# The first GEMM of a conditioned transformer block, from 96 to 84 matmuls for each pair of row tiles

## The chip, the cores and the metric

One core of a Trainium2 chip runs the whole kernel. Times are device microseconds (us) of one execution. TensorE (PE) does the matmuls, VectorE (DVE), ScalarE (ACT) and GpSimd (POOL) the elementwise work, SyncE (SP) issues DMAs. Each engine takes its instructions strictly in the order in which they are written, and waits at semaphores.

## What is computed

```python
q_emb = relu(cond @ W3 + b3)                       # one row of 1024 for each batch
v_sum = sum(x, axis=1)                             # x: 8 batches of 512 rows x 1024
y = relu(((512 * x + v_sum) * q_emb) @ W2 + b2)    # the first stage, 4096 x 1024 x 1024
scores = y @ w_router; idx = top 64 rows of each batch
# a transformer block (attention, gated FFN) on the 512 chosen rows
# its rows replace those of y, and the output is x + the result
```

All of it in float32, with two float32r parts for each operand, see below.

## The kernel before

**Products.** Every matmul operand is split in a high part (a float32r copy, made by ACT) and a low part (source minus high part, by DVE or POOL). `three` issues three matmuls for one product: high with high, high with low, low with high (lines 432 to 434).

**First stage.** A batch is 512 rows, which are four tiles `j` of 128. Its transposed input comes in eight chunks `kc` of 128x512 (`xT`, four buffers). For each chunk ACT sums the columns (`x_sums`, L874), DVE adds the sum and multiplies by `q_emb` (`x_chunks`, L1395), ACT makes the high part (L883), DVE the low part (L1400). PE computes a tile in `y_tile`: 8 chunks x 2 column halves x 3 = 48 matmuls of 128x512, that is 96 for two tiles. DVE evicts the two PSUM banks and adds the bias (L1415), ACT applies relu in place (L887) and stores the tile to an internal DRAM tensor (L889), DVE forms the router's score (L1420), POOL adds the tile to the rows of x (`x_plus_y`, L1246), which SP had loaded, and SP stores the sum to the output. The matmuls of batch 0 run chunk by chunk as the weights arrive (`first_batch`); the loops over the other batches are written out by hand in `windows`, on each engine.

**Router.** For two batches at a time (pass `k` = 0 to 3), PE transposes the scores (`score_rows`), DVE does eight rounds of max and replace (`top_rounds`, L1434 and L1436) and a scan (`top_ranks`, L1443), PE spreads the ranks to 128 partitions (`spread_ranks`, L496), DVE makes indices (`top_index`, L1450), POOL gathers the rows (`gather`, L1262). ACT and DVE normalise them (`routed`), PE transposes (`routed_T`), DVE and ACT split them. Passes 0 to 2 lie inside the first stage; pass 3 lies under the V projection.

**V projection.** `v_part` is 6 matmuls of one row tile and one chunk; its weights are split by ACT (L866) and POOL (L1239). The attention and the FFN follow. The FFN already uses Strassen's scheme in Winograd's form on its weights.

Of the kernel before, what the change touches and what calls it, by code (L numbers as in the profile page):

```python
# [24 lines left out]
P = 128  # L25
# [15 lines left out]
W_V = KC  # L41
# [17 lines left out]
N_CONSTS = Z_YBASE + ST  # L59
# [16 lines left out]
def build(nc, x_t, x_rows, cond_t, w3, wstream, cols, rows, shape_consts, angles, out):  # L76
# [12 lines left out]
    with ctx:  # L89
# [65 lines left out]
        xx = skib(64, 128).rearrange("p (b k q n) -> p b k q n", b=2, k=KC, q=2)  # L155
        hT = skib(64, 96).rearrange("p (k q n) -> p k q n", k=KC, q=2)
# [13 lines left out]
        sc = small[:, 80:88].rearrange("p (j b) -> p j b", b=2)  # L170
# [10 lines left out]
        def sem(name):  # L181
# [113 lines left out]

        block = ctx.enter_context(nc.Block())
# [3 lines left out]
        def _(sp):  # L300
# [23 lines left out]
            sp.dma_start(consts[:], shape_consts).then_inc(d_consts, 16)  # L324
            sp.dma_start(bias_row, rows[0:1, :].broadcast_to([P, D])).then_inc(d_bias, 16)
            sp.dma_start(wr_row, rows[1:2, :].broadcast_to([P, D])).then_inc(d_wr, 16)
            for kc in range(4):
                load_xT(1, kc)
            for j in range(TT):

                if j < 3:
                    sp.wait_ge(w_lo, 6 + j)
                load_x(0, j)

            def store(b, j):
                t = b * TT + j
                sp.wait_ge(out_row, t + 1)
                sp.dma_start(out[bass.ds(t * P, P), :], xrow[:, j, :]).then_inc(d_out[j], 16)

            def window(b):  # L340


                known = isinstance(b, int)
                for j in range(TT):
                    ahead = b + 1 + j // 2
                    if not known or ahead < BATCH:
                        for kc in range((2 * j + 4) % KC, (2 * j + 4) % KC + 2):
                            load_xT(ahead, kc)
                    if j > 0:
                        store(b, j - 1)  # L350
                    elif not known or b > 0:
                        store(b - 1, TT - 1)
                    if j < 2 and (not known or b > 0):
                        sp.wait_ge(d_out[j + 2], 16 * b)
                        load_x(b, j + 2)
                    if j >= 2 and (not known or b < BATCH - 1):
                        sp.wait_ge(d_out[j - 2], 16 * b + 16)
                        load_x(b + 1, j - 2)

            window(0)  # L360
            with sp.Fori(1, BATCH - 2) as b:
                window(b)
            window(BATCH - 2)

            sp.wait_ge(x_lo, BATCH * KC)
            for kc in range(5):
                load_w(W_V + kc, raw_wv[kc], d_w8[kc])
            window(BATCH - 1)
            for kc in range(5, KC):
                sp.wait_ge(w_lo, W_V + kc - 4)  # L370
                load_w(W_V + kc, raw_wv[kc - 5], d_w8[kc])
            store(BATCH - 1, TT - 1)
            sp.wait_ge(y_biased, BATCH * TT)
            sp.dma_start(bias_row, rows[2:3, :].broadcast_to([P, D])).then_inc(d_bias, 16)

            for u in range(3):
                sp.wait_ge(w_lo, W_V + 5 + u + 1)
                load_w(W_QK + u, raw[:, u, :], d_raw3[u])
# [16 lines left out]
            def load_gu(t):  # L395

                slot = (t - 1) % 2
                if t == 1:
                    sp.wait_ge(w_hi, W_FIRST)
                    sp.wait_ge(w_lo, W_FIRST)  # L400
                elif t == 2:
                    sp.wait_ge(mix_lo, 4)
# [10 lines left out]
            for s in range(2):  # L413
                if s == 0:
                    sp.wait_ge(c_used, 1)
                load_w(W_DOWN + s, down_raw[:, s, :], d_dn[s])
# [12 lines left out]
        def _(pe):  # L429
# [15 lines left out]
            def y_chunk(p, kc, j, banks):  # L445

                xk = [xx[:, p, kc, q, j * P:(j + 1) * P] for q in range(2)]
                for half in range(2):
                    cut = slice(half * 512, half * 512 + 512)
                    last = three(bank(banks + half), xk, (w8[:, kc, 0, cut], w8[:, kc, 1, cut]), kc == 0, kc == KC - 1)  # L450
                return last

            def first_batch():

                pe.wait_ge(d_cond, 16)
                q_emb(0)
                for kc in range(KC):
                    if kc < KC - 1:
                        q_emb(kc + 1)
                    pe.wait_ge(x_lo, kc + 1)  # L460
                    pe.wait_ge(w_lo, kc + 1)
                    for j in range(TT - 1):
                        last = y_chunk(0, kc, j, 2 * j)
                        if kc == KC - 1:
                            last.then_inc(y_mm, 1)
# [1469 lines left out]
```

## Time and profile before

| | us |
|---|---|
| median of 3 runs (lowest to highest) | 1268.47 (1267.95 to 1269.28) |
| the profiled execution | 1268.64 |
| its span, first to last instruction | 1266.4 |
| PE, DVE, ACT, POOL busy in the span | 1234.0, 886.0, 506.7, 462.5 |

The profiled execution's time is its span and 2.2 us around it, and it is 0.17 above the median. Matmuls overlap in the records, so the distance between their starts, not their durations, tells what one costs. In the rows below a time in square brackets is how long the engine sat idle before the instruction, with what ended it.

### The profile page before, as it was taken

The numbers are of one execution on the slowest core, as the hardware profiler recorded it, in microseconds if no ns is written. First come the engines' busy times: TensorE is split into PE (matmuls) and PEld (weight loads), VectorE is DVE, ScalarE is ACT, GpSimd is POOL, SyncE is SP. The second block draws the span as 40 slices with busy tenths as digits, with TensorE's granted clock in tenths as the row PEclk, the third lists the DMA queues.
The fourth block names the chain that finished last, engine by engine and source line by source line (L and its number), as shares of the span: only waits on it lengthen the run. The fifth ranks groups of instructions, "written<-read, shape, count | busy, mean of one in ns | idle before, by whom it ended". The sixth has DMA issues, their size and how long they took to land.

```text
span 1266.4 us, 18880 instructions
## 1 busy us (share of the span) xinstructions
PE 1234.0 (97%) x6960; PEld 1075.5 (85%) x6960; DVE 886.0 (70%) x1117; ACT 506.7 (40%) x823; POOL 462.5 (37%) x202
## 2 busy tenths in 40 slices
PE   7989999999999999999989999999999999999998
PEld 6868888888887888888868879999999999888886
DVE  3686775867768477777784569999888888544443
ACT  3443333242233144544453245555455555422220
POOL 3333333233348243343444443232222222544442
PEclk9999999999999999999999999999999999999999
DMA  8576455565644111111113243315232240342231
GB/s 283 187 236 217 165 199 199 178 209 198 233 174 167 54 54 64 50 50 66 50 50 117 100 166 134 134 67 200 76 126 113 89 152 16 109 159 97 99 99 66
DMA packets 50127, 164.72 MB, mean 130 GB/s; under 512 B 5392, under 2 KB 5520, under 8 KB 50064
## 3 DMA queue, kind: packets, MB, share of 16 engines
q1 hardware_dynamic: 41856, 133.96, 30.8%
q10 hardware_dynamic: 5712, 20.97, 4.2%
q0 software_dynamic: 2496, 8.91, 2.1%
q8 instruction: 43, 0.70, 0.2%
q14 instruction: 20, 0.16, 0.0%
HBM read 126.08 MB, written 37.75 MB: 129 GB/s over the span
## 4 chain that ended last, share of the span: by engine, by line
PE 84%; DVE 10%; issue 3%; ACT 2%; DMA 0%; ACTq 0%; SPq 0%; DVEq 0%; POOLq 0%; POOL 0%
PE psum L432 28%; PE psum L434 27%; PE psum L433 27%; PE psum L595 1%; DVE plain L1555 1%; DVE split L1784 1%; DVE split L1583 1%; DVE plain L1567 1%; ACT split L991 1%; DVE plain L1395 0%; DVE plain L1436 0%; DVE plain L1415 0%; DVE split L1400 0%; DMA plain<-wstream 0%; DVE small L1434 0%
## 5 line engine op out<-in xcount | busy, mean ns | idle before, releaser
L432 PE MATMUL psum<-split 128*128 128x512 f32 (+3 forms) x1936 | 660.5, 341 | 14.4 <-DVE plain L1415 4.8
L434 PE MATMUL psum<-split 128*128 128x512 f32 (+3 forms) x1936 | 649.6, 336 | 0.0
L433 PE MATMUL psum<-split 128*128 128x512 f32 (+3 forms) x1936 | 649.4, 335 | 0.0
L432 PEld LDWEIGHTS psum<-split 128*128 128x128 f32 x1936 | 368.5, 190 | 62.1 <-issue 10.6
L434 PEld LDWEIGHTS psum<-split 128*128 128x128 f32 x1936 | 368.3, 190 | 37.4
L433 PEld LDWEIGHTS psum<-split 128*128 128x128 f32 x1936 | 368.9, 191 | 33.1
L1239 POOL TENSOR_TENSOR split<-plain,split 128x1024 fp32r<-128x1024 f32 x60 | 148.2, 2479 | 109.6 <-ACT split L866 61.3
L1246 POOL TENSOR_TENSOR plain<-plain 128x1024 f32<-128x1024 f32 x32 | 109.2, 3411 | 214.2 <-ACT plain L887 206.7
L1354 POOL TENSOR_TENSOR split<-ffn_raw,split 128x1024 fp32r<-128x1024 f32 x30 | 76.0, 2534 | 233.8 <-ACT split L1140 233.8
L1822 DVE TENSOR_TENSOR m_parts<-plain,m_parts 128x512 fp32r<-128x512 f32 x32 | 68.6, 2150 | 84.6 <-ACT m_parts L1169 84.6
L1364 POOL TENSOR_TENSOR split<-down_raw,split 128x1024 fp32r<-128x1024 f32 x32 | 77.7, 2429 | 87.2 <-ACT split L1178 87.2
L1140 ACT ACTIVATE split<-ffn_raw 128x1024 fp32r<-128x1024 f32 x75 | 79.1, 1056 | 59.2 <-DVE ffn_raw L1778 42.4
L432 PE MATMUL psum<-split,m_parts 128*128 128x512 f32 x256 | 99.7, 389 | 0.3 <-DVE m_parts L1822 0.3
L433 PE MATMUL psum<-split,m_parts 128*128 128x512 f32 x256 | 99.6, 389 | 0.0
L434 PE MATMUL psum<-split,m_parts 128*128 128x512 f32 x256 | 99.6, 389 | 0.0
L887 ACT ACTIVATE plain<-plain 128x1024 f32<-128x1024 f32 x32 | 33.9, 1061 | 148.8 <-DVE plain L1415 148.8
L1395 DVE TENSOR_SCALAR plain<-plain,small 128x512 f32<-128x512 f32 x64 | 78.4, 1259 | 5.4 <-ACT plain L874 5.1
L1178 ACT ACTIVATE split<-down_raw 128x1024 fp32r<-128x1024 f32 x32 | 33.8, 1060 | 108.5 <-PE psum L434 99.5
L1420 DVE SCALAR_TENSOR_TENSOR plain<-plain 128x1024 bf16<-128x1024 f32 x32 | 41.4, 1294 | 36.1 <-ACT plain L887 36.1
L1784 DVE TENSOR_TENSOR split<-ffn_sum,split 128x1024 fp32r<-128x1024 f32 x30 | 56.8, 1893 | 12.2 <-ACT split L1140 12.1
L883 ACT ACTIVATE split<-plain 128x512 fp32r<-128x512 f32 x64 | 37.4, 625 | 69.0 <-DVE plain L1395 68.9
L1784 DVE TENSOR_TENSOR split<-ffn_raw,split 128x1024 fp32r<-128x1024 f32 x45 | 54.7, 1222 | 14.8 <-ACT split L1140 14.8
(135 smaller groups left out, 1290.1 us busy)
## 6 DMA issues: line engine op xcount, KB each, us to landing
plain<-wstream SPq DMA_DIRECT2D x60, 512.0 KB, 3.5
ffn_raw<-wstream SPq DMA_DIRECT2D x30, 1024.0 KB, 6.7
plain<-x_t SPq DMA_DIRECT2D x64, 256.0 KB, 2.7
plain<-x_rows SPq DMA_DIRECT2D x32, 512.0 KB, 5.2
out<-plain SPq DMA_DIRECT2D x32, 512.0 KB, 4.1
down_raw<-wstream SPq DMA_DIRECT2D x32, 512.0 KB, 3.4
y_middle<-plain ACTq DMA_DIRECT2D x16, 512.0 KB, 2.7
y_first<-plain ACTq DMA_DIRECT2D x8, 512.0 KB, 5.8
```

What stands on the lines that cost most here:

```text
L432: nc.tensor.matmul(out_ap, w_hl[0], x_hl[0], start=start, stop=False, skip_group_check=True)
L433: nc.tensor.matmul(out_ap, w_hl[0], x_hl[1], start=False, stop=False, skip_group_check=True)
L434: return nc.tensor.matmul(out_ap, w_hl[1], x_hl[0], start=False, stop=stop, skip_group_check=True)
L1140: nc.scalar.activation(ring[:, c % 4, 0], combo_source(t, k), ACT.Copy).then_inc(c_hi, 1)
L1239: nc.gpsimd.tensor_tensor(dst_slot[:, 1, :], src, as_f32(dst_slot[:, 0, :]), ALU.subtract).then_inc(w_lo, 1)
L1246: nc.gpsimd.tensor_tensor(xrow[:, j, :], xrow[:, j, :], y[:, j % 2, :], ALU.add).then_inc(out_row, 1)
L1354: nc.gpsimd.tensor_tensor(ring[:, c % 4, 1], combo_source(t, k), as_f32(ring[:, c % 4, 0]), ALU.subtract).then_inc(c_lo_pool, 1)
L1364: nc.gpsimd.tensor_tensor(ring[:, slot, 1].rearrange("p x n -> p (x n)"), down_raw[:, s % 2, :], as_f32(ring[:, slot, 0].rearrange("p x n ...
L1395: nc.vector.tensor_scalar(xT[:, kc % 4, :], xT[:, kc % 4, :], vs[:, p, kc:kc + 1], qe[:, kc, bass.ds(b, 1)], ALU.add, ALU.mult).then_inc(x ...
L1420: nc.vector.scalar_tensor_tensor(junk[:, 0:D], y[:, j % 2, :], 1.0, wr_row, ALU.mult, ALU.mult, accum_out=sc[:, j, p:p + 1]).then_inc(y_sc ...
L1784: nc.vector.tensor_tensor(ring[:, c % 4, 1], combo_source(t, k), as_f32(ring[:, c % 4, 0]), ALU.subtract).then_inc(c_lo, 1)
L1822: nc.vector.tensor_tensor(m_parts[:, s, 1, :], row(m, f), as_f32(m_parts[:, s, 0, :]), ALU.subtract).then_inc(m_lo, 1)
```

## The change

Batch 0 stays plain. The other seven batches are 14 pairs `Pn` of row tiles. A pair's product with W2 (1024 x 1024) is computed by the same seven-product scheme: the pair's input is four quarters (side x half of the columns), the weights are four blocks of 512 x 512. Each product is 4 chunks x 3 = 12 matmuls, so a pair takes 7 x 12 = 84.

- Weight combinations T1, T3, T2, T4 are made once, in batch 0 (`combo_sum`, `combo_hi`, `combo_lo`).
- For each pair DVE makes four sums (`sum_s1` to `sum_s4`) and seven low parts (`part_lo`), ACT seven high parts (`part_hi`), in a ring of eight slots. The scaling of x (`x_mods`) moves to ACT, with `x_means` on DVE.
- A pair's results go through three accumulating banks (0 to 2 or 3 to 5) and bank 6. ACT copies partial results out (`copy_c` for V, `copy_a` for C11, `copy_b`), DVE adds banks (`y_v`, `y_11`, `y_rest`). Product 4 waits for `y_v`, product 6 for `y_11` of its own pair, because they write on top of the bank that was read.
- The bias comes by a matmul of four partitions for batch 0 and pairs 0 and 1; from pair 2 on ACT copies it into PSUM (`seed`) before the pair.
- x goes to the output by a DRAM to DRAM copy (`copy_x`); POOL's addition becomes a DMA that accumulates into the output.
- The router has two passes, for batches 0 to 5 (six partitions) and 6 and 7.
- V's low parts move from POOL to DVE (`wv_low`).

The core of the diff, as it reads after the change:

```python
def product(Pn, i):                                   # PE
    c = 3 * (Pn % 2)
    b = (c, c + 1, c + 2, 6, c + 1, c, c + 2)[i]
    pe.wait_ge(x_lo, KC + PRODUCTS * Pn + i + 1)
...
    if i == 0 and Pn > 1:  pe.wait_ge(y_part, 4 * (Pn - 2) + 3)
    if i == 3 and Pn > 0:  pe.wait_ge(y_copy, 3 * (Pn - 1) + 2)
    if i == 4:             pe.wait_ge(y_part, 4 * Pn + 1)      # y_v(Pn)
    if i == 6:             pe.wait_ge(y_part, 4 * Pn + 2)      # y_11(Pn)
    if i in (0, 2) and Pn >= PLAIN:
        pe.wait_ge(y_seed, 2 * (Pn - PLAIN) + (1 if i == 0 else 2))
...
for Pn in range(PAIRS):                               # PE; PAIRS = 14
    for i in range(PRODUCTS):
        product(Pn, i)
        if Pn == PAIRS - 4 and i == 4:          score_rows(0)
        if Pn == PAIRS - 2 and i in (1, 3, 5):  spread_ranks((i - 1) // 2)
        if Pn == PAIRS - 1 and i in (1, 3, 5):  routed_T((i - 1) // 2)

for Pn in range(PAIRS - 1):                           # ACT
    b, odd = Pn // 2 + 1, Pn % 2 == 1
    more = b + 1 < BATCH
    if Pn > 0: copy_b(Pn - 1)
    if odd:
        if more: x_sums(b + 1, (6, 7)); x_mods(b + 1, range(4, KC))
        copy_c(Pn)
    part_hi(Pn + 1, 0); part_hi(Pn + 1, 1)
    if not odd and Pn > 0: copy_c(Pn)
    if Pn > 0: y_out(Pn - 1)                          # 2 x relu, 2 x store
    if Pn >= PLAIN: seed(Pn + 1)                      # 2 copies into PSUM
    part_hi(Pn + 1, 2); part_hi(Pn + 1, 3)
    copy_a(Pn)
    part_hi(Pn + 1, 4)
    if not odd and more: x_sums(b + 1, range(4))
    part_hi(Pn + 1, 5)
    if not odd and more: x_mods(b + 1, (0, 1))
    part_hi(Pn + 1, 6)
    if Pn == PLAIN - 1: seed(PLAIN)
    if not odd and more: x_mods(b + 1, (2, 3)); x_sums(b + 1, (4, 5))

for Pn in range(PAIRS - 1):                           # DVE
    b, Q, odd = Pn // 2 + 1, Pn + 1, Pn % 2 == 1
    top_now = Pn == PAIRS - 3
    if odd:
        y_rest(Pn - 1)
        if b + 1 < BATCH: x_means(b + 1, 1)
        sum_s1(Q); y_v(Pn)
    else:
        sum_s1(Q)
        if Pn > 0: y_rest(Pn - 1)
    part_lo(Q, 0); sum_s3(Q)
    part_lo(Q, 1); sum_s2(Q)                          # round 2 before part_lo(Q, 1) if top_now
    if not odd and Pn > 0: y_v(Pn)
    part_lo(Q, 2)                                     # round 3 before it if top_now
    if Pn == PAIRS - 2: top_index(0, 2 + 2 * Pn)
    score(2 + 2 * Pn)
    sum_s4(Q); part_lo(Q, 3)                          # round 4 before sum_s4 if top_now
    if top_now: y_11(Pn); score(3 + 2 * Pn)           # and round 5
    else:       score(3 + 2 * Pn); y_11(Pn)
    part_lo(Q, 4)
    if not odd and b + 1 < BATCH: x_means(b + 1, 0)
    if Pn == PAIRS - 2: top_index(1, 4 + 2 * Pn)
    part_lo(Q, 5); part_lo(Q, 6)                      # rounds 6, 7, top_ranks(0) if top_now
    if Pn == PLAIN - 1: bias_rows()
    if Pn == PAIRS - 2: top_index(2, 4 + 2 * Pn)      # rounds 0, 1 at Pn == PAIRS - 4
# then, for the last pair
routed_norm(0); routed_score(0, 2 * PAIRS); y_rest(PAIRS - 2); routed_full(0); y_v(PAIRS - 1)
routed_norm(1); routed_low(0); wv_low(0); wv_low(1); routed_full(1); y_11(PAIRS - 1)
routed_norm(2); wv_low(2); score(2 * PAIRS); routed_low(1); wv_low(3); routed_full(2)
...
top_ranks(1); routed_score(1, ...); routed_score(2, ...); top_index(ST - 1, BATCH * TT)

def copy_c(Pn):                                       # ACT; copy_a waits x_used for 4, copy_b for 7
    act.wait_ge(x_used, PRODUCTS * Pn + 2)
    s = 4 + 2 * Pn
    act.wait_ge(y_score, s - 2)
    for u in (s, s + 1):
        act.wait_ge(d_y[u % 4], 16 * (u // 4))
        act.wait_ge(d_out[u % 4], 16 * (u // 4))
    nc.scalar.activation(z_tile(s + 1)[:, 512:D], bank(3 * (Pn % 2)), ACT.Copy).then_inc(y_copy, 1)

def x_plus_y(s):                                      # POOL
    pool.wait_ge(y_relu, s + 1)
    pool.wait_ge(d_x[b % 4], 32 * (b // 4) + 32)
    pool.dma_start(out[...], z_tile(s), accum_op=ALU.add).then_inc(d_out[s % 4], 16)

def spread_ranks(k):                                  # PE; one bank for k = 0, 1, 2
    pe.wait_ge(top_rank, 1 if k < 3 else 2)
    if k != 3: after(pe, idx_f, k)
...
```

`part_hi(Q, i)` and `part_lo(Q, i)` read the sums for i = 0 (S1), 1 (S3), 5 (S4), 6 (S2), and `sum_s1` of an even `Q` waits for the whole batch's `x_mods`. `part_hi` of a slot waits until the product eight slots back is done.

## Rows read from the trace of the kernel before

**Rows 1.** The page's head.
```profile
span 1266.4 us, 18880 instructions
```
**Rows 2.** The page's part 4, the chain that ended last, by engine.
```profile
PE 84%; DVE 10%; issue 3%; ACT 2%; DMA 0%; ACTq 0%; SPq 0%; DVEq 0%; POOLq 0%; POOL 0%
```
**Rows 3.** Timeline of DVE, evictions of tiles (start us, duration us).
```profile
92.49 1.22 DVE L1415 TENSOR_TENSOR plain<-psum,plain 128x1024 f32<-128x1024 f32 x1 [0.58 <-PE psum L434]
103.37 1.23 DVE L1415 TENSOR_TENSOR plain<-psum,plain 128x1024 f32<-128x1024 f32 x1 [2.78 <-PE psum L434]
...
181.27 1.22 DVE L1415 TENSOR_TENSOR plain<-psum,plain 128x1024 f32<-128x1024 f32 x1 [0.62 <-PE psum L434]
```
**Rows 4.** Timeline of PE: two idle times, and V's first matmul.
```profile
69.05 0.79 PE L432 MATMUL psum<-split 128*128 128x512 f32 x1 [4.81 <-DVE plain L1415]
...
383.66 0.48 PE L432 MATMUL psum<-split 128*128 128x512 f32 x1
...
756.05 1.09 PE L737 MATMUL psum<-consts,plain 128*128 128x128 f32 x8 [2.72 <-DVE plain L1696]
```
**Rows 5.** Windows of 2 us: busy by engine, granted clock (PEclk), DMA share, GB/s.
```profile
68.00:70.00 2.00, 0.95 (x2) 0.83 (x3) 0.99 (x1) 0.97 (x1) 0.00 (x0) 0.64 0.82 260
70.00:72.00 2.00, 2.00 (x6) 1.55 (x5) 1.88 (x3) 1.45 (x5) 1.84 (x1) 0.51 1.02 274
...
756.00:758.00 2.00, 1.86 (x14) 1.65 (x15) 2.00 (x2) 0.00 (x0) 0.00 (x0) 1.00 0.68 236
```
**Rows 6.** The chain in order of time, a matmul of 128x512.
```profile
320.12 0.23 PE psum L432
```
**Rows 7.** Groups by line and shape, 100 to 320 us (busy, mean ns).
```profile
L1400 DVE TENSOR_TENSOR split<-plain,split 128x512 fp32r<-128x512 f32 x39 | 25.3, 689 | 4.9 <-ACT split L883 4.9
L1420 DVE SCALAR_TENSOR_TENSOR plain<-plain 128x1024 bf16<-128x1024 f32 x20 | 24.5, 1226 | 22.5 <-ACT plain L887 22.5
L1415 DVE TENSOR_TENSOR plain<-psum,plain 128x1024 f32<-128x1024 f32 x20 | 24.3, 1214 | 26.6 <-PE psum L434 26.6
L883 ACT ACTIVATE split<-plain 128x512 fp32r<-128x512 f32 x38 | 21.9, 624 | 32.1 <-DVE plain L1395 32.1
L887 ACT ACTIVATE plain<-plain 128x1024 f32<-128x1024 f32 x20 | 21.2, 1060 | 102.0 <-DVE plain L1415 102.0
```
**Rows 8.** The same view, 560 to 950 us: ACT copies from PSUM.
```profile
L1163 ACT ACTIVATE gu_sb<-psum 128x1024 f32<-128x1024 f32 x8 | 8.2, 1028 | 6.7 <-PE psum L434 6.7
L1154 ACT ACTIVATE gu_sb<-psum 128x512 f32<-128x512 f32 x8 | 4.8, 596 | 0.9
```
**Rows 9.** Timeline around one relu with its store (ACTq: DMA issue by ACT).
```profile
228.38 1.06 ACT L887 ACTIVATE plain<-plain 128x1024 f32<-128x1024 f32 x1 [6.90 <-DVE plain L1415]
229.47 1.23 DVE L1420 SCALAR_TENSOR_TENSOR plain<-plain 128x1024 bf16<-128x1024 f32 x1 [1.13 <-ACT plain L887]
...
229.60 0.34 ACTq L889 DMA_DIRECT2D y_middle<-plain  x1
230.13 0.63 ACT L874 ACTIVATE plain<-plain 128x512 bf16<-128x512 f32 x1 [0.69 <-ACT plain L887]
...
230.88 0.63 ACT L874 ACTIVATE plain<-plain 128x512 bf16<-128x512 f32 x1
```
**Rows 10.** Timeline of DVE, two successive router rounds.
```profile
236.87 0.68 DVE L1434 MAX8 small<-plain 2x8 f32<-2x512 f32 x1 [0.15 <-DVE plain L1436]
...
238.58 0.68 DVE L1434 MAX8 small<-plain 2x8 f32<-2x512 f32 x1
```
**Rows 11.** Timeline of DVE, end of the last router pass.
```profile
408.83 1.21 DVE L1443 TENSOR_TENSOR_SCAN plain<-plain 2x512 f32<-2x512 f32 x1
411.26 0.75 DVE L1450 TENSOR_SCALAR_CACHE_REDUCE plain<-psum,consts 128x512 bf16<-128x512 f32 x1 [1.22 <-PE psum L496]
```
**Rows 12.** The page's part 6 and the DMA view, whole span (median us to landing).
```profile
plain<-x_rows SPq DMA_DIRECT2D x32, 512.0 KB, 5.2
...
plain<-y_middle,idx POOLq DMA_INDIRECT x4, 5.3
```

More of the change, by code:

```diff
@@ L340, in window @@
[L340 to L358, printed above, removed]
@@ L443, in q_emb, with y_chunk, bias @@
                 last.then_inc(qe_mm, 1)
[L445 to L451, printed above, removed]
+            FIRST_HALF = (W_B11, W_B21)
+            SECOND_HALF = (W_BT, W_B22)
+            def y_chunk(kc, j, banks):
+                xk = [x0[:, j, kc, q, :] for q in range(2)]
+                for half, side in enumerate((FIRST_HALF, SECOND_HALF)):
+                    wt = side[kc // 4]
+                    three(bank(banks + half), xk, (wt[:, kc % 4, 0, :], wt[:, kc % 4, 1, :]), kc == 0, False)
+            def bias(b, sel, start, stop):
+                return nc.tensor.matmul(bank(b), bias_sel[:, sel, :], bias_r, start=start, stop=stop, skip_group_check=True)
             def first_batch():
@@ new lines, in _ @@
+            routed(0)
+            copy_b(PAIRS - 2)
+            y_out(PAIRS - 2)
+            copy_c(PAIRS - 1)
+            routed(1)
+            routed_split(0)
+            wv_part(0)
+            wv_part(1)
+            copy_a(PAIRS - 1)
+            routed(2)
+            wv_part(2)
+            routed_split(1)
+            wv_part(3)
+            wv_part(4)
+            copy_b(PAIRS - 1)
+            routed_split(2)
+            y_out(PAIRS - 1)
+            wv_part(5)
+            wv_part(6)
@@ L1524, in _ @@
[L1524 to L1536 removed]
+                x_first(kc)
+                if kc == 3:
+                    combo_sum(0)
@@ new lines, in _ @@
+            combo_sum(7)
+            x_means(1, 1)
+            x_mods(1, range(4, KC))
+            dve.wait_ge(d_wr, 16)
+            sum_s1(0)
+            part_lo(0, 0)
+            sum_s3(0)
+            part_lo(0, 1)
+            sum_s2(0)
+            part_lo(0, 2)
+            score(0)
+            sum_s4(0)
+            part_lo(0, 3)
+            part_lo(0, 4)
+            score(1)
+            part_lo(0, 5)
+            combo_lo(6)
+            combo_lo(7)
+            y_v(0)
+            part_lo(0, 6)
@@ new lines, in _ @@
+            routed_full(1)
+            y_11(PAIRS - 1)
+            routed_norm(2)
+            wv_low(2)
+            score(2 * PAIRS)
+            routed_low(1)
+            wv_low(3)
+            routed_full(2)
+            y_rest(PAIRS - 1)
+            wv_low(4)
+            routed_low(2)
+            for u in range(1, 4):
+                score(2 * PAIRS + u)
+            wv_low(5)
+            def v_out(i, banks):
+                dve.wait_ge(d_bias, 80)
+                if i in (1, 2):
+                    for s in (2, 3):
+                        dve.wait_ge(d_y[s], 16 * BATCH)
+                        dve.wait_ge(d_out[s], 16 * BATCH)
+                nc.vector.tensor_tensor(V[:, V_HOME[i], :], pair(banks), bias_row, ALU.add).then_inc(v_sb, 1)
```

1024 lines of the change are left out of this document (697 added, 327 removed).

## The prediction

> **What bounds the kernel now.** I read the page's head and the chain that ended last first: of a span of 1266.4 us [rows 1] the chain lies on PE for 84%, on DVE for 10 [rows 2]. So matmuls taken away count, unless what feeds them becomes late. Next the timeline of the evictions: one tile comes 10.88 after the other (92.49, 103.37), and eight tiles take 88.78 (92.49 to 181.27) [rows 3]. Eight times 10.88 is 87.0; the other 1.7 are one router pass on PE. Forty-eight matmuls in 10.88 are 0.227 each, which is also the distance that the chain shows [rows 6]. So batches 1 to 7 run at PE's pace, whatever DVE and ACT do behind it, with one hole: PE stands still for 4.81 before 69.05, when batch 1 waits for an eviction [rows 4]. Last the durations on DVE and ACT, since the change turns their slack into work.
>
> **What PE saves at most.** Fourteen pairs times 12 matmuls times 0.227 are 38.1. Added are 8 matmuls for the bias of batch 0 and 2 each for pairs 0 and 1: 12 x 0.227 = 2.7. The hole of 4.8 goes, with the 1.5 that follow it: the granted clock was 0.64 and 0.51 of full, so 1.2 GHz, from some time before 69.05 until about 72 [rows 5]. With nothing late, 38.1 + 6.3 - 2.7 - about 1 for the router's late end is 41 off, 1228. That is the low bound.
>
> **What an odd or even pair costs on DVE and ACT.** Prices: a DVE operation of 128x512 0.69, of 128x1024 1.22, a score 1.31 with reading its accumulator; an ACT copy of 128x512 0.63, relu 1.06 [rows 7]; from PSUM 0.60 and 1.03 [rows 8]; a column sum 0.75 (230.13 to 230.88); a store costs ACT 0.69 until the next instruction [rows 9], of two stores the first is issued under the second relu, so two relus and two stores take 2.7. An independent instruction starts 0.1 before the end of the one before it; a handover between engines takes 0.04 (relu's end at 229.44, the score at 229.47 [rows 9]). Seeds into PSUM and ACT's scaling of x are not in the trace: between 0.60 (copy out of PSUM) and 0.63 (copy in SBUF), 0.55 and 0.65 as far bounds; I take 0.6. Sums: DVE 7 x 0.69 + 4 x 0.69 + 2 x 1.31 + 3 x 0.69 + 1.22 = 13.5 a pair, ACT 16 to 17. A pair on PE is 84 x 0.227 = 19.04. Neither engine is full, but both take their work in order, so I lay out one pair, from its first matmul. Product i starts at 2.72 i and its end is seen 0.2 late.
>
> *Even pair.* ACT copy_b 0.24 to 1.27; DVE y_rest to 3.11, low part 0 and S3 to 4.33; ACT high part 1 to 5.00; copy_c to 6.28 (after product 1); DVE y_v to 7.0, needed at 10.9. ACT y_out to 8.88, two seeds to 9.9, high part 2 to 10.5. Behind it on DVE stand low part 2 (11.2), a score (12.5), S4 (13.2), low part 3 (13.8), a score (15.0), y_11 (15.7). Product 6 wants y_11 at 16.3: 0.6 to spare. ACT then has six column sums and four scalings of the next batch among its high parts, one of which waits for x_means behind y_11, and ends at 20.6, 1.6 into the odd pair.
>
> *Odd pair.* copy_b 1.6 to 2.6, y_rest to 4.5, x_means, ACT's four scalings to 6.8, S1 to 7.5, y_v to 8.1 (in time), high 0, low 0, S3 to 9.5, high 1 to 10.2, y_out to 12.8, seeds to 13.8, high 2 to 14.4, low 2 15.1, score 16.4, S4 17.1, low 3 17.7, score 18.9, y_11 19.6. Product 6 waits 3.3. What is behind it is not late: the ring is a pair ahead. An odd pair takes 22.35, two pairs 41.4, where before a batch took 44.4 (half of 88.78). Of 6.0 saved on matmuls and the router, half goes into this wait.
>
> **The ends of the stage.** Batch 0 ended at 69.05 - 4.81 = 64.24 [rows 4], and 8 bias matmuls make that 66.05. DVE owes eight weight sums and low parts of 1.22 before (20 us); most lie beside PE's first tiles, the first low part is there at about 64, so pair 0 starts in time, but the last two combinations push its y_11 to 86.7 for 82.8: 3.9 of waiting. Pair 1 has no seeds, waits 2.5; pair 2's first seed waits for bias_rows, 0.5. Pairs 0 and 1 have 86 matmuls, 19.5. Pair 10: score_rows waits 1.4 for a score and costs 0.5: 21.0. Pair 11: six router rounds of 1.71 each [rows 10] stand on DVE, y_11 ahead of a score: wait 2.9, pair 22.0, and DVE ends the scan 7.5 into pair 12. There spread_ranks(0) waits until 7.6, spread_ranks(1) from 13.8 to 18.1 for top_index(0), which stands behind low part 2 and with it behind ACT's y_out and seeds; spread_ranks(2) another 0.6: pair 12 28.0. Its idle 4.3 lies between 2.72, after which the clock was 1.00, and 4.81, after which it was not [rows 4, 5]: 0, or 1.5 as above; I take half, 0.8. Pair 13 with three routed_T (1.1 each) and waits of 2.5, 1.0 and 1.4 for norms: 27.0. V's first matmul waits 2.3 for routed_full(2), behind a score and low parts on DVE.
>
> Sum: 66.05 + 23.4 + 22.0 + 0.5 + 4 x 41.4 + 21.0 + 22.0 + 28.8 + 27.0 + 2.3 = 378.6, before 383.66 [rows 4]: 5.1 earlier. Before, the last ranks' index instruction came at 411.26, 1.2 after the scan's end (408.83 + 1.21) [rows 11]. Now eight rounds start later behind three scores and V's low parts (1.1 more from V's start), and top_index(3) stands behind two routed scores, 2.6 instead of 1.2: 1.4. PE has no slack there in this reckoning. 5.1 - 1.1 - 1.4 = 2.6 off. What follows is unchanged. 1268.64 - 2.6 = 1266.0 for a profiled execution; that one was 0.17 over the median, so 1265.9.
>
> **Edits costed at nothing.** POOL's additions (109 us of its time) were off the path. copy_x on SP queues behind x_t loads that wait for low parts of the pair; a tile's copy is needed a pair later. The accumulating DMA is not in the trace. copy_c two pairs on waits for it, some 15 after it is issued. Bounds: a gather from POOL's queue 5.3, a load of the same rows 5.2 [rows 12], both in turn 10.5. Hidden, 4.5 to spare. By the Trainium skill, Collectives: The Full Stack, "The bandwidth ceiling: the fold count and why AG ≠ RS ≠ AR", a DMA that adds reads two sources and moves half as much in the same time; that doubles 5 to about 10, and no row of this trace has such a DMA.
>
> **The rivals.**
> 1. *ACT and DVE keep up.* If ACT's backlog of 1.6 is worked off and handovers are shorter, y_11 is early enough. For: each engine is under 17 of 19. Against: the laid out chain has 16 links in series. Gives back 4 x 3.3 + 2.9 + 2.5 + 3.9 = 22.5: 1243; down to 1228 with the router's waits too.
> 2. *The clock falls in the waits (the other side).* Place: the idle of product 6 in pairs 0, 3, 5, 7, 9, 11, of 2.9 to 3.9. For: after 4.81 idle it was at 1.2 GHz [rows 5]. Against: after 2.72 it was not [rows 4, 5]. Price 1.5 each, 9 in all: 1275. It decides from the fourth such pair on. The Trainium skill, TensorE: Matmul & The Clock Gate, "Why this matters for your kernels", warns of idle gaps between bursts for this reason. By that rule, what saved 12 matmuls loses part of its worth at every such wait; the trace agrees at 69.05.
> 3. *The even pairs miss too.* They have 0.6 to spare; 1 us more on DVE's chain costs 0.4 on each even pair and 1 on each odd: 8, 1274.
> 4. *The accumulating DMA is later than 15.* At 20 copy_c stands 5 late in six even pairs: 30, 1296. That the DMAs are not faster than POOL's adding is then all the change did.
>
> **How the numbers follow.** Forecast 0.40, its own range 1259 to 1272; rival 1 0.28, rival 2 0.14, rival 3 0.11, rival 4 0.07. The range 1243 to 1281 leaves out rival 4 and the lower half of rival 1. 0.2% of 1268 is 2.5, about what a measurement can tell from no change. Faster by more: half of the forecast's chance, all of rival 1, little of 2 and 3: 0.51. Within: 0.18. Slower: 0.31.
>
> **What would show it.** First matmul of pair 0 near 66; pairs of 84 matmuls 0.227 apart; PE idle of about 3 ahead of product 6 in odd pairs only, released by the add of bank c + 2 into C11 (y_11), granted clock 1.00 after it; 41.4 from even pair to even pair; pair 12 of 28 with waits at spread_ranks; V's first matmul at about 379. Two pairs near 38 make me wrong towards rival 1; a clock of half after short waits towards rival 2; copy_c released by a DMA towards rival 4.

## The result, and the profile after

The changed kernel takes 1277.26 us (median of 8 runs, 1274.91 to 1284.24) against 1268.97 for the kernel before (8 runs, 1267.95 to 1269.31): a ratio of 1.008, 95% interval 1.0055 to 1.0105. It is slower by 8.3 us where 2.6 off were forecast. Its 8 runs lie at two levels, five from 1274.9 to 1278.2 with a mean granted clock of 0.981 to 0.983, three from 1283.5 to 1284.2 with 0.975 to 0.977; the profile is of an execution at the upper level (1283.7, span 1281.9). Every run of before had 0.995 to 0.998.

That clock is the first thing to see. One minus the mean clock, times the span, is 0.003 x 1266.4 = 3.8 us before and 0.023 x 1281.9 = 29.5 after (some of it while PE was idle, which costs nothing). Between the two levels it is some 9, and their times lie some 8 apart. The page's head, its parts 1 and 4, and the group of part 5 that carries product 6:

```profile
span 1281.9 us, 18381 instructions
...
PE 1224.2 (95%) x6796; PEld 1059.1 (83%) x6796; DVE 880.3 (69%) x1182; ACT 613.1 (48%) x996; POOL 364.4 (28%) x198
...
PE 53%; DVE 11%; issue 3%; ACT 1%; ACTq 0%; DVEq 0%; POOLq 0%; POOL 0%
...
L521 PE MATMUL psum<-w_t,x_ring 128*128 128x512 f32 x168 | 72.9, 434 | 22.0 <-DVE plain L1785 21.9
```

The work moved as the change says: PE's busy time is down by only 9.8 of the 38.1 that were taken away, although 168 matmuls are gone, and 22 us of idle time stand before one group, that of product 6, released by L1785, which is `y_11`. The timeline of PE shows each of those waits (and three others on the way):

```profile
50.75 0.47 PE L521 MATMUL psum<-w_b,x_ring 128*128 128x512 f32 x1 [1.83 <-DVE bias_rs L1705]
...
116.92 0.77 PE L521 MATMUL psum<-w_t,x_ring 128*128 128x512 f32 x1 [4.93 <-DVE plain L1785]
161.48 0.77 PE L521 MATMUL psum<-w_t,x_ring 128*128 128x512 f32 x1 [3.32 <-DVE plain L1785]
206.25 0.76 PE L521 MATMUL psum<-w_t,x_ring 128*128 128x512 f32 x1 [3.60 <-DVE plain L1785]
206.81 0.63 PE L522 MATMUL psum<-w_t,x_ring 128*128 128x512 f32 x1
207.24 0.63 PE L523 MATMUL psum<-w_t,x_ring 128*128 128x512 f32 x1
...
340.49 0.47 PE L521 MATMUL psum<-w_t,x_ring 128*128 128x512 f32 x1 [3.11 <-DVE plain L1785]
...
395.32 0.47 PE L521 MATMUL psum<-split 128*128 128x512 f32 x1 [0.74 <-issue]
...
422.02 1.12 PE L638 MATMUL psum<-plain,consts 2*128 2x512 f32 x2 [2.81 <-DVE plain L1831]
```

The waits of pairs 3 to 9 are 3.3 to 3.6, close to the forecast 3.3. But the matmuls behind them come 0.43 apart (206.81, 207.24), not 0.227. Windows of 2 us (busy of PE, PEld, DVE, ACT, POOL, then granted clock, DMA share, GB/s), of the startup and of pair 5's product 6, say why:

```profile
48.00:50.00 2.00, 0.92 (x5) 0.42 (x3) 1.89 (x4) 0.00 (x1) 0.00 (x0) 1.00 0.17 30
50.00:52.00 2.00, 1.25 (x5) 1.01 (x6) 2.00 (x3) 0.23 (x1) 0.00 (x0) 0.86 0.90 305
52.00:54.00 2.00, 2.00 (x5) 0.83 (x3) 2.00 (x2) 1.92 (x3) 0.00 (x0) 0.50 0.84 246
...
204.00:206.00 2.00, 0.00 (x0) 0.00 (x0) 2.00 (x4) 0.99 (x2) 0.00 (x0) 0.76 1.05 238
206.00:208.00 2.00, 1.75 (x4) 1.49 (x5) 1.91 (x4) 0.00 (x0) 0.00 (x0) 0.50 0.96 190
208.00:210.00 2.00, 2.00 (x6) 1.52 (x5) 0.69 (x1) 0.00 (x0) 0.00 (x0) 0.50 0.00 0
210.00:212.00 2.00, 2.00 (x7) 1.54 (x6) 0.00 (x0) 0.25 (x1) 0.00 (x0) 0.53 0.00 0
212.00:214.00 2.00, 2.00 (x11) 1.60 (x9) 1.19 (x2) 1.29 (x2) 0.00 (x0) 1.00 0.00 0
```

The clock fell to half (1.2 GHz) inside the idle time and came back only when product 6 was over: 12 matmuls, each 0.43 - 0.227 later, are 2.4 us on top of the wait. The eviction of pair 3 (`copy_b`) and that of pair 5 give the period, and that of pair 11 the end of its stretch in the table below:

```profile
166.98 1.02 ACT L1100 ACTIVATE plain<-psum 128x1024 f32<-128x1024 f32 x1 [6.76 <-PE psum L523]
...
211.75 1.03 ACT L1100 ACTIVATE plain<-psum 128x1024 f32<-128x1024 f32 x1 [6.75 <-PE psum L523]
...
345.06 1.03 ACT L1100 ACTIVATE plain<-psum 128x1024 f32<-128x1024 f32 x1 [4.68 <-PE psum L523]
```

Two pairs take 44.77, no less than a batch of before (44.4). The profiled execution against the forecast of 1266.0 for it, stretch by stretch (pairs 0, 1 and 2 by their first product's first matmul at 73.96, 94.72 and 122.18, later ones by `copy_b` less 0.24):

| stretch | forecast | measured | off |
|---|---|---|---|
| to pair 0's first matmul | 66.05 | 73.96 | +7.9 |
| pair 0 | 23.4 | 20.8 | -2.6 |
| pair 1, and the first seed | 22.5 | 27.5 | +5.0 |
| pairs 2 to 9 | 165.6 | 178.1 | +12.5 |
| pairs 10 and 11 | 43.0 | 44.5 | +1.5 |
| pairs 12 and 13, wait before V | 58.1 | 50.5 | -7.6 |
| V's first matmul to the last index | 30.1 | 29.4 | -0.7 |
| index to the end | 855.1 | 857.2 | +2.1 |
| sum | | | +18.1 |

Around the span lie 1.8 now and 2.2 before, which makes it 17.7 for the execution.

### The profile page after: what moved, and what is told of

It reads as the page before. It is cut to its first block, busy times and chain, and to the rows that moved or that the text cites. A ratio compares the mean times of both kernels' runs of the same rounds, so it can differ in the third digit from the quotient of the medians.

```text
span 1281.9 us, 18381 instructions
## 1 busy us (share of the span) xinstructions
PE 1224.2 (95%) x6796; PEld 1059.1 (83%) x6796; DVE 880.3 (69%) x1182; ACT 613.1 (48%) x996; POOL 364.4 (28%) x198
## 4 chain that ended last, share of the span: by engine, by line
PE 53%; DVE 11%; issue 3%; ACT 1%; ACTq 0%; DVEq 0%; POOLq 0%; POOL 0%
PE psum L521 17%; PE psum L523 17%; PE psum L522 17%; DVE split L2293 2%; PE psum L738 1%; DVE plain L2064 1%; DVE split L2092 1%; DVE plain L2076 1%; DVE ffn_sum L2281 1%; ACT split L1270 1%; DVE ffn_sum L2271 0%; DVE plain L1822 0%; DVE small L1820 0%; DVE split L2215 0%; DVE plain L2257 0%
## 5 line engine op out<-in xcount | busy, mean ns | idle before, releaser
L521 PE MATMUL psum<-split 128*128 128x256 f32 (+2 forms) x1424 | 458.3, 322 | 8.9 <-DVE split L2092 2.4
L523 PE MATMUL psum<-split 128*128 128x256 f32 (+2 forms) x1424 | 449.8, 316 | 0.0
L522 PE MATMUL psum<-split 128*128 128x256 f32 (+2 forms) x1424 | 449.3, 315 | 0.0
L521 PEld LDWEIGHTS psum<-split 128*128 128x128 f32 x1424 | 271.8, 191 | 33.8 <-issue 10.3
L523 PEld LDWEIGHTS psum<-split 128*128 128x128 f32 x1424 | 271.6, 191 | 17.0
L522 PEld LDWEIGHTS psum<-split 128*128 128x128 f32 x1424 | 272.1, 191 | 13.6
L1518 POOL TENSOR_TENSOR split<-plain,split 128x1024 fp32r<-128x1024 f32 x44 | 108.2, 2464 | 104.7 <-ACT split L1009 56.8
L1526 POOL DMA_DIRECT2D out<-plain x32 | 27.8, 881 | 303.1 <-ACT plain L1109 275.8
L1772 DVE TENSOR_TENSOR x_ring<-plain,x_ring 128x512 fp32r<-128x512 f32 x98 | 66.4, 687 | 59.1 <-ACT x_ring L1048 58.4
L521 PE MATMUL psum<-w_t,x_ring 128*128 128x512 f32 x168 | 72.9, 434 | 22.0 <-DVE plain L1785 21.9
L521 PE MATMUL psum<-w_b,x_ring 128*128 128x512 f32 x216 | 87.7, 406 | 3.6 <-DVE bias_rs L1705 1.8
L523 PE MATMUL psum<-w_b,x_ring 128*128 128x512 f32 x216 | 85.9, 398 | 0.0
L522 PE MATMUL psum<-w_b,x_ring 128*128 128x512 f32 x216 | 85.8, 397 | 0.0
L1048 ACT ACTIVATE x_ring<-plain 128x512 fp32r<-128x512 f32 x98 | 58.9, 622 | 55.7 <-DVE plain L1758 26.7
```

Source lines behind the costliest of these rows:

```text
L521: nc.tensor.matmul(out_ap, w_hl[0], x_hl[0], start=start, stop=False, skip_group_check=True)
L522: nc.tensor.matmul(out_ap, w_hl[0], x_hl[1], start=False, stop=False, skip_group_check=True)
L523: return nc.tensor.matmul(out_ap, w_hl[1], x_hl[0], start=False, stop=stop, skip_group_check=True)
L1048: nc.scalar.activation(part_slot(n)[:, :, 0, :], part_source(Q, i), ACT.Copy).then_inc(x_hi, 1)
L1518: nc.gpsimd.tensor_tensor(dst_slot[:, 1, :], src, as_f32(dst_slot[:, 0, :]), ALU.subtract).then_inc(w_lo, 1)
L1526: pool.dma_start(out[bass.ds((b * TT + j) * P, P), :], z_tile(s), accum_op=ALU.add).then_inc(d_out[s % 4], 16)
```

## The experiments

All are edits of the changed kernel and ran beside the kernel before (medians 1269.05 beside experiments 1, 3, 5 and 6, 1268.86 beside 2, 4, 7 and 8, 1268.81 beside 9 and 10). None changes what is computed.

**1. Dummy matmuls ahead of the wait.** Only the clock is touched: twelve matmuls into an unused bank fill the idle time ahead of product 6 in odd pairs up to 9.

```diff
+                if i == 6 and Pn % 2 == 1 and Pn < PAIRS - 4:
+                    for _ in range(12):
+                        nc.tensor.matmul(bank(7), W_B22[:, 0, 0, 0:P], W_B22[:, 1, 0, :], ...)
                 if i == 6:
                     pe.wait_ge(y_part, 4 * Pn + 2)
```

> The changed kernel with 12 matmuls of 128x512 into the unused bank 7 ahead of product 6's wait in pairs 1, 3, 5, 7 and 9. They compute nothing that is used and take 12 x 0.227 = 2.7 us, less than the wait of 3.1 to 4.9 in which they stand, so y_11 releases product 6 when it did. Theory A (the clock is half of the loss): PE is never idle long enough, product 6 runs at full clock, and its 12 matmuls take 2.7 instead of 5.1: 5 x 2.4 = 12 us off the profiled 1283.7, 1272; less off the median of 1277, since the clock did not fall equally in all runs. Theory B (the waits alone set the time, the low clock lies beside other work): no change, 1277.

1270.4 (12 runs, 1268.4 to 1276.4), ratio to before 1.0017 (1.0006 to 1.0028). `y_11` comes at most 0.1 earlier in the pair, and the matmuls behind it are at full clock:

```profile
198.42 0.50 PE L521 MATMUL psum<-w_t,x_ring 128*128 128x512 f32 x1 [0.79 <-DVE plain L1789]
...
198.00:200.00 2.00, 1.58 (x7) 1.31 (x8) 2.00 (x4) 0.00 (x0) 0.00 (x0) 1.00 1.04 207
200.00:202.00 2.00, 2.00 (x11) 1.65 (x10) 0.87 (x2) 0.52 (x1) 0.00 (x0) 1.00 0.02 2
```

Two pairs take 41.6 to 42.1, close to the forecast's 41.4. 60 matmuls of pure waste made the kernel 6.9 us faster by the medians; so the half clock is the main part of the loss of 8.3, and the wait itself was priced right. From profile to profile it is 13.4, of which 10.9 lie in pairs 2 to 9; in this execution the clock also held at pair 11, where no dummies stand and PE idled for 3.11.

**2. Four dummies.** The same with `range(4)`, which leaves some 2.3 to 2.6 of idle time.

> As with 12 matmuls ahead of product 6's wait, but 4: idle time of PE is 3.3 - 0.9 = 2.4 instead of 3.3 in pairs 3 to 9. Before, PE was idle for 2.72 and kept its clock. Theory A (it is the length of the idle time): the clock holds after pairs 3 to 9 as it did with 12, 1270 to 1272. Theory B (the clock needs more work than that): it falls as in the changed kernel, 1277.

1270.29 (10 runs, 1268.8 to 1276.9), 1.0022 (1.0008 to 1.0036): as good as twelve by the median. In the profile the clock held after 2.60 and 2.32 (198.91, 240.53) and fell after 2.32 in pairs 3 and 9, here the latter:

```profile
282.18 0.50 PE L521 MATMUL psum<-w_t,x_ring 128*128 128x512 f32 x1 [2.32 <-DVE plain L1789]
...
240.00:242.00 2.00, 1.47 (x6) 1.23 (x7) 2.00 (x4) 0.00 (x0) 0.00 (x0) 1.00 1.11 221
242.00:244.00 2.00, 2.00 (x10) 1.63 (x10) 0.97 (x2) 0.37 (x1) 0.00 (x0) 1.00 0.09 18
282.00:284.00 2.00, 1.82 (x6) 1.51 (x7) 1.93 (x4) 0.00 (x0) 0.00 (x0) 0.78 0.96 190
```

The same length of idle time went both ways in one execution: at 2.3 us these runs do not tell which it will be, and that fits a spread of 8 us between runs of one kernel.

**3. y_11 ahead of one score.** The pair's second score goes behind `y_11`.

```diff
+                y_11(Pn)
+                score(3 + 2 * Pn)
...
-                    score(3 + 2 * Pn)
-                    y_11(Pn)
```

> The changed kernel with y_11 ahead of the second score in every pair, as pair 11 already has it. A score is 1.3 us of DVE. Theory A: the waits of odd pairs shrink from 3.3 to 2.0, and as PE was idle for 2.72 in the kernel before without its clock falling, the clock holds: (1.3 + 2.4) x 5 = 18 off the profiled 1283.7, 1265 to 1266. Theory B: 1.3 x 5 = 6.5 off, 1271. Theory C (score and y_11 are not what releases product 6, it is ACT's copy_a): no change.

1267.89 (11 runs, 1265.9 to 1270.8), 0.9992 (0.9983 to 1.0001). The waits are 2.2 to 2.5 in pairs 3 to 9, about 1.2 less, and the clock held in three of the four: at 2.17 it fell in pair 3 and held in pair 9. The change with one score moved is no slower than the kernel before.

**4. y_11 ahead of both scores.**

```diff
+                sum_s4(Q)
+                part_lo(Q, 3)
+                y_11(Pn)
                 score(2 + 2 * Pn)
...
-                sum_s4(Q)
-                part_lo(Q, 3)
+                score(3 + 2 * Pn)
...
-                    score(3 + 2 * Pn)
-                    y_11(Pn)
```

> The changed kernel with y_11 ahead of both scores in DVE's list (low part 2, S4, low part 3, y_11, then the two scores). Two scores are 2.6 us. In the run with y_11 ahead of one score the odd waits were 2.2 to 2.5 and the clock held in most of them. Theory A (links in series): odd waits of 0.8 to 1.1, pairs of pairs 39.3 apart, 6 us less than that run's 1267.9: 1262. Theory B (the scores, now later, hold up copy_c of a later pair through y_score, or something else takes their place): no gain over 1267.9.

1264.56 (5 runs, 1260.1 to 1265.5), 0.9957 (0.9939 to 0.9975). Product 6 waits 1.2 to 1.5, at full clock; two pairs take 39.6 to 39.9. New at pair 2: PE waits 2.58 for its first seed, which waits for `bias_rows`, behind the low parts on DVE. In the forecast that wait was 0.5; it had been hidden by the long wait of pair 1. It too brought the clock down, from the third matmul behind it on.

```profile
119.27 0.47 PE L521 MATMUL psum<-w_t,x_ring 128*128 128x512 f32 x1 [2.58 <-ACT psum L1080]
...
197.59 0.47 PE L521 MATMUL psum<-w_t,x_ring 128*128 128x512 f32 x1 [1.50 <-DVE plain L1785]
...
329.63 1.12 PE L638 MATMUL psum<-plain,consts 6*128 6x512 f32 x2 [3.35 <-DVE plain L1831]
```

**5. The bias wait late.** `wait_ge(bias_ok, 2)` stands ahead of a whole chunk of batch 0; here it stands directly ahead of the first bias matmul.

```diff
                     if kc == KC - 1:
-                        pe.wait_ge(bias_ok, 2)
...
                         if kc == KC - 1:
+                            if s == 0:
+                                pe.wait_ge(bias_ok, 2)
                             bias(2 * s, 0, False, True)
```

> The changed kernel with PE's wait for the bias row moved from ahead of chunk 7 of batch 0 to just ahead of the first bias matmul, 6 matmuls later. In the profile PE was idle for 2.2 us there and then ran at half clock from 51.3 to about 61. Theory A (the idle time brings the clock down, and that costs 5 us, and pair 0 starts 7 earlier): batch 0 ends 6 to 7 us earlier; pair 0 then waits 3 to 4 for y_11, as forecast, because DVE's list is the next bound: 2 to 4 off in all. Theory B (DVE's list is the bound anyway): pair 1 starts when it did, no change.

1275.91 (6 runs, 1270.9 to 1276.7), 1.004 (1.0026 to 1.0055). The 1.83 at 50.75 and the half clock behind it are gone, and pair 0 then waits 3.62 for `y_11`, close to the forecast's 3.9. But all of the startup's loss comes back as pair 0's wait and the half clock behind it: pair 1's first matmul is at 95.14, and in the changed kernel it was at 94.72. That is the second theory, DVE's list was the bound anyway. V starts 7.6 earlier in the profile (387.69), and 6.8 of that are pair 1, which waited 0.52 at full clock and not 4.93 with half clock behind it; the edit does not reach that wait (see pair 1 below). The median is 1.4 lower, and the runs of the two kernels overlap. The profile shows one more thing, pair 3:

```profile
154.99 0.47 PE L521 MATMUL psum<-w_t,x_ring 128*128 128x512 f32 x1 [3.31 <-DVE plain L1785]
...
154.00:156.00 2.00, 1.01 (x5) 0.86 (x6) 2.00 (x6) 0.00 (x0) 0.00 (x0) 1.00 1.04 215
156.00:158.00 2.00, 2.00 (x7) 1.62 (x6) 1.34 (x3) 0.00 (x0) 0.00 (x0) 0.61 0.35 68
```

The first matmul is at full clock (0.47, not 0.77), and the clock falls a microsecond later. Looking at the first matmul alone would have called this one held.

**6. Bias by matmuls in every pair.** No seeds, two more matmuls a pair.

```diff
-SEEDS = 2 * (PAIRS - PLAIN)
+SEEDS = 0
...
-                if i in (0, 2) and Pn >= PLAIN:
-                    pe.wait_ge(y_seed, 2 * (Pn - PLAIN) + (1 if i == 0 else 2))
-                elif i == 0:
+                if i == 0:
...
-                if Pn >= PLAIN:
-                    seed(Pn + 1)
```

> One part of the change undone: the bias of pairs 2 to 13 comes by two matmuls a pair, as in pairs 0 and 1, and ACT writes nothing into PSUM. PE has 24 matmuls more, 5.4 us. ACT's two seeds (1.1 us) leave the chain that leads to y_11 in every pair. Theory A: odd waits shrink from 3.3 to 3.3 - 1.1 - 0.45 = 1.8, the clock holds: 5.4 - 6 x 1.6 - 5 x 2.4 = 16 off the profiled 1283.7, 1268. Theory B (no clock): 4 off, 1273. Theory C (the seeds help, as they take work off PE): 5 slower.

1267.32 (11 runs, 1265.2 to 1270.0), 0.9988 (0.9979 to 0.9997). Waits at product 6 in pairs 3 to 9 fall to 0.9 to 1.3, at full clock, and two pairs take 41.9. Two seeds of 0.6 on ACT stood ahead of high part 2 and so of `y_11`. Without them the wait is 2.4 to 2.7 shorter in pairs 5 to 9 (3.32 to 3.61 down to 0.92). The seeds are 1.1 of that; most of the rest is that PE comes to product 6 later, since a bias matmul costs it more than 0.227.

**7. y_11 early, bias by matmuls, bias wait late.** The three edits together.

> y_11 ahead of both scores, the bias by two matmuls in every pair, and PE's wait for the bias row of batch 0 six matmuls later. Theory A: links saved are 2.6 and 1.1, the waits of odd pairs go away, two pairs take 39.0 (84 + 2 matmuls each); against the run with matmul bias alone (1267.3, odd waits 0.9 to 2) 5 to 7 off, 1261. Theory B (with the waits gone, PE's 24 matmuls for the bias show in full): slower than y_11 ahead of both scores alone.

1260.52 (4 runs, 1259.9 to 1261.4), 0.9937 (0.992 to 0.9953), clock 0.992 or 0.993 in each run. No idle time over 0.15 stands ahead of product 6 in pairs 3 to 9; two pairs take 40.7, where 39.0 were expected. The rows around a bias matmul (four partitions, `bias_rs`) of pair 5 tell why:

```profile
202.42 0.39 PE L520 MATMUL psum<-w_t,x_ring 128*128 128x512 f32 x1
202.74 0.50 PE L542 MATMUL psum<-bias_rs 4*128 4x512 f32 x1
203.17 0.50 PE L518 MATMUL psum<-w_b,x_ring 128*128 128x512 f32 x1
203.50 0.39 PE L519 MATMUL psum<-w_b,x_ring 128*128 128x512 f32 x1
```

From 202.42 to 203.50 are 1.08 where two steps of 0.227 would be 0.45, so one bias matmul costs 0.63, not 0.227. Four of them are 2.5, and 168 x 0.227 + 2.5 = 40.7. So the seeds save PE 1.3 a pair, not 0.45.

**8. The stores late instead.** ACT makes high parts 2 and 3 and `copy_a` ahead of `y_out` and the seeds, with `y_11` early and the bias wait late.

```diff
+                part_hi(Pn + 1, 2)
+                part_hi(Pn + 1, 3)
+                copy_a(Pn)
                 if Pn > 0:
                     y_out(Pn - 1)
                 if Pn >= PLAIN:
                     seed(Pn + 1)
-                part_hi(Pn + 1, 2)
-                part_hi(Pn + 1, 3)
-                copy_a(Pn)
```

> ACT makes high parts 2 and 3 and copy_a before y_out and the seeds, instead of after; DVE has y_11 ahead of both scores; the wait for the bias row is six matmuls later. The 3.8 us of y_out and seeds leave the chain to y_11. Theory A (the chain was the whole cause): no waits at product 6 at all, two pairs take 38.1 to 38.5, V starts at about 360; against the changed kernel 5 x (3.3 + 2.4) + 6 and more off: 1252 to 1258. Theory B (another wait takes its place: the DMA that accumulates starts 3.8 later and copy_c two pairs on waits for it, with 8.4 us to landing in the profile): copy_c is released by a DMA, and the gain is under 10.

1268.07 (10 runs, 1264.7 to 1270.5), 0.9992 (0.9982 to 1.0002): a miss. Product 6 in pairs 3 to 9 waits no more than 0.2, but product 4 waits 1.15 to 1.43 for `y_v`, because `copy_c` is late. The groups on ACT and the DMA view, 110 to 330 us, of this kernel:

```profile
L1091 ACT ACTIVATE plain<-psum 128x512 f32<-128x512 f32 x10 | 5.9, 588 | 7.1 <-DMA out<-plain 5.1 <-PE psum L523 2.0
...
out<-plain POOLq DMA_DIRECT2D x21, 512.0 KB, 9.0
```

and the same two of the changed kernel:

```profile
L1091 ACT ACTIVATE plain<-psum 128x512 f32<-128x512 f32 x10 | 5.9, 588 | 4.4 <-PE psum L523 4.4
...
out<-plain POOLq DMA_DIRECT2D x18, 512.0 KB, 8.7
```

The accumulating DMA is hidden only where its store is early: with `y_out` later, `copy_c` waits for it. That is rival 4's mechanism, made by the order of ACT. But it is not what makes this kernel slower than the same one with ACT's order left alone (experiment 10 below, 1262.74): the last eviction of pair 11 comes at 319.19 here and at 319.36 there. The loss lies in pairs 12 and 13, where PE stood 5.68 at 359.56 for `routed_T(0)`; that of pair 13 comes at 379.39 and 373.05.

**9 and 10. Seeds kept, rows early or not.** Both have `y_11` ahead of both scores and the bias wait late. Run 9 also moves `bias_rows` up:

```diff
+                y_11(Pn)
+                if Pn == PLAIN - 1:
+                    bias_rows()
...
                 part_lo(Q, 6)
-                if Pn == PLAIN - 1:
-                    bias_rows()
```

> The copies of the bias into PSUM by ScalarE are kept; y_11 stands ahead of both scores as in the second order tried, the wait for the bias row stands late in batch 0, and DVE makes the bias rows directly behind y_11 of pair 1, 4.3 us earlier, so that pair 2's first copy is not waited for. Theory A (the waits ahead of the copies and of product 6 are all there is to the loss; a copy by ScalarE costs TensorE nothing once its rows are early): pairs of 19.9 each in the loop, two pairs 39.7 against 40.7 with bias by matmuls, pair 2 starts without the 2.58 of idle time, V's first matmul 375.3 - 2.6 - up to 2 for the startup = 371 to 373, median 1259 to 1261. Theory B (ScalarE is the next bound: what the copies save in the loop is given back in the last two pairs, where its high parts are late for the router and for V): the wait at the first spreading of ranks stays at 3.3 against 1.5, V's first matmul at 373 to 375, median 1262 to 1264, behind the 1260.5 of the kernel with bias by matmuls.

> As the other kernel of this call, but DVE makes the bias rows where the changed kernel has them, behind its low parts of pair 1. It tells the part of the early rows from the part of the late bias wait. Theory A: the 2.58 of idle time ahead of pair 2's first matmul is there again; median 2 to 3 above the other kernel, 1261 to 1264, and against the 1264.6 of the same order with the early bias wait 0 to 3 lower. Theory B: idle time there is absorbed by a later wait (product 6 of pair 2 or 3), both kernels within 1.

Rows early: 1259.12 (5 runs, 1258.2 to 1260.3), 0.9923 (0.991 to 0.9937). Rows where they were: 1262.74 (5 runs, 1260.5 to 1264.0), 0.9947 (0.9933 to 0.996). The 2.60 ahead of pair 2 is there in the second and gone in the first (369.98 and 373.77 for V's first matmul). The 3.8 between them are 2.6 of wait and the half clock behind it. The first theory's times came out; but the second's wait at `spread_ranks(0)` (3.38 and 3.34, against 1.51 with bias by matmuls) was there too, so what ACT and DVE owe the router is a real cost, only smaller than what the seeds save. Rows early is the fastest kernel of all, 9.7 us under before; over experiment 7 (1.4) it leads by less than their intervals are wide.

```profile
192.33 0.47 PE L521 MATMUL psum<-w_t,x_ring 128*128 128x512 f32 x1 [1.52 <-DVE plain L1785]
```

## Why the prediction was wrong, step by step

**The failed step** is the choice, in the rivals, that the clock holds in waits of 2.9 to 3.9. It was read from two rows of before: held after 2.72, fell after 4.81 [rows 4, 5]. The waits lay between, the forecast took them to be on the side of 2.72 and priced them at nothing beyond their length, and rival 2 got a chance of 0.14. In the changed kernel the clock fell at product 6 of every odd pair from 1 to 11. The Trainium skill, TensorE: Matmul & The Clock Gate, "Why this matters for your kernels", warned of idle gaps between bursts of matmuls; here the traces agree, at 2.4 us each in pairs 1 to 9, and the clock fell behind shorter gaps as well (last section).

**Its price** was mis-sized as well: 1.5 for each wait, from the stretch behind 69.05 [rows 5]. Measured are 2.4 for pairs 1 to 9, since 12 matmuls run at half clock, and 1.5 for pair 11, where it fell a microsecond behind the wait. Five times 2.4 are 12.0 of the 17.5 by which pairs 1 to 9 are over; 2.4 are pair 1's longer wait, 0.7 the other four, and 2.4 are left. Of these 0.8 are pair 1's two bias matmuls (below); experiment 1's four periods, too, are 1.6 over the forecast's. Rival 2 as written gave 1275, and the median is 1277.3. Experiment 1 shows the cause alone: PE released at the same point, clock held, 41.6 to 42.1 for two pairs.

**The startup was missed, and it cost next to nothing.** Pair 0 was to start at 66.05 and starts at 73.96. PE waits 1.83 at 50.75 for the bias row, which the forecast did not count, and then runs at half clock until about 61, some 5 us. DVE's list is late there: three of its instructions, at 34.10, 37.25 and 44.74, took 2.09, 2.88 and 2.59, where the like took 0.69, 0.74 and 0.55 elsewhere, each while POOL ran a `tensor_tensor` (L1553) of 2.4 to 2.9; that POOL slowed them was not tried. The 1.83 did not always bring the clock down: in experiments 1 and 2 it stayed at 1.00 behind the same 1.83. But there, and in experiment 5, pair 0 then waited 3.62 to 3.64 for `y_11`, which came at 90.2 to 90.7 and not at 86.7, and pair 1 started no earlier (95.14 in experiment 5, 94.72 in the changed kernel, 89.45 in the forecast). So of the 5.3 that stand in the table up to pair 1, the step that failed is pair 0's `y_11`, reckoned 3.5 too early; the stall at 50.75 hid it. That experiment 5's wait of 3.62 is near the forecast's 3.9 is luck: PE, too, came to product 6 later, at 86.6 and not at 82.8.

**The bias matmuls** were priced at 0.227, 2.7 for 12. One alone costs 0.63 (experiment 7), and two in a row cost 0.87 at full clock (behind 51.8 in experiment 1). By that the 12 are some 6, an estimate.

**Pair 1** waited 4.93, not 2.5, for `y_11`. The chain was laid out with 0.69 of ACT for each store. The timeline of ACT's DMA issues (a row for two stores between them):

```profile
107.10 4.13 ACTq L1061 DMA_DIRECT2D y_first<-plain  x2
```

The second issue alone took 3.19, and high part 2 behind it came at 111.33. Experiment 6 has the same list ahead of this `y_11` and a pair 0 that waited only 0.65: there the two took 1.27, and pair 1 waited 2.05, so 2.86 less of issue went with 2.88 less of wait. Experiment 5 has 1.27 and 0.52, behind a pair 0 that had waited; with `y_11` early it was 2.94 and 2.05 in experiment 4, 1.27 and 1.95 in 9. So the extra wait is a store whose issue blocked ACT; it is read from these profiles and no edit tried it, and why it blocked in some executions is open. With 2.4 of half clock it makes 4.8 of the 5.0.

**What held.** The odd pairs' wait (3.3 forecast, 3.32 to 3.61 measured) and that of pair 11 (2.9, 3.11), each released by `y_11`; the even pairs with none; 0.227 for a matmul at full clock; two pairs near 41.4 once the clock holds (41.6 to 42.1). The seeds took 0.60 and 0.58, as taken. Rival 1 is out: the 16 links in series are real, and only reordering them or taking links out shortened the waits. Rival 3 is out, since even pairs did not wait. Rival 4 is out in the changed kernel: `copy_c` never waited for a DMA there, at 8.4 us for an accumulating 512 KB. By the Trainium skill, Collectives: The Full Stack, "The bandwidth ceiling: the fold count and why AG ≠ RS ≠ AR", it would have been about 10, an estimate; the trace agrees in kind, 8.4 beside the 4.9 of the plain store of as many bytes (`y_middle`), a factor of 1.7.

**The end of the stage** was forecast too long by 7.6: pair 13 took 22.4, not 27.0, since none of the three waits for norms came, V waited 0.74 and not 2.3, and pair 12 had 27.1 for 28.8. They are missing in experiment 9 as well (22.4 for pair 13), where PE is 25 us earlier, so they are an error of the reckoning, not a gift of PE's lateness. Without this error, which happened to lead towards the measured time, the forecast would have been 1258.3, and the other steps were 19 off together.

**"What follows is unchanged"** was off by 2.1. 1.3 of these lie behind the last scatter: it is issued at 1276.15 and the span ends 5.8 later, before 4.4 (1261.96 to 1266.4), and 5.7 to 5.8 later in experiments 1, 5 and 7. Why is open.

## What to carry to other kernels

A wait on TensorE costs its length only while the clock holds. Where one row held and another fell, a wait between them is not safe: here price it with the matmuls of the next stretch at half rate as well, up to 2.4 us a time. A stall that is taken away ahead of another bound gives nothing back, as the one at the startup. When a faster scheme frees the bound engine, look at what its first product waits for in each queue's order, and put that ahead of everything nobody waits for (two scores here): this order alone turned 8 us lost into 4 won. And a wait removed shows the next one behind it, so look again before the next edit.

## What the runs showed of the hardware that was not expected

- All idle times of 3.1 to 3.7 us at product 6 in the profiles of the changed kernel and of experiment 5 led to half clock; of all others in the same place one did not (3.11 in experiment 1). From 1.5 to 2.7 it went both ways: held after 2.72 [rows 4], 2.60 (experiment 2), 2.46 and 2.42 (experiment 3), and 1.52 (experiment 5, 68.96); fell after 2.58 to 2.60 (ahead of pair 2 in experiments 4, 8 and 10), 1.98 (experiment 7, 110.75) and 1.51 (experiment 7, 68.86); and did either after 2.32, 2.17 and 1.83. Which it is, is not told by the length of the idle time alone, and what else decides was not tried.
- One kernel can run at two levels 8 us apart, each with its own mean granted clock (0.983 and 0.976), where its waits lie in this range; the 8 runs of the kernel before spread over 1.4, and 20 later ones over 3.0.
- The drop can come behind the wait: at 154.99 in experiment 5 the first matmul was at full clock and the stretch behind it at 0.61.
- Issuing one store from ACT took 0.33 in most places, 1.99 at 108.29 in experiment 4 and 3.19 at 108.04 in the changed kernel; all that ACT had next waited.
- An accumulating DMA of 512 KB from SBUF to DRAM landed 8.4 us after its issue (median) and occupied POOL for 0.88.
- A matmul of four partitions between matmuls of 128 took 0.63 of PE's time where one of those takes 0.227 (experiment 7, 202.74); why is open.
